# Second half of a vision tower on one Trainium2 core: normalised rows a slot ahead, polynomials before the low halves, first values behind the scores

### What is the reference?

```python
def polymax(x):
    x_lin = jnp.where((x >= -100.0) & (x <= 0), x, 0.0)
    lin = jnp.where((x >= -100.0) & (x <= 0), -0.01 * x_lin + 1.0, 0.0)
    poly = jnp.where(x > 0, jnp.where(x > 0, x, 0.0) ** 2 + 1.0, 0.0)
    return (poly + lin) / 1000.0

def _L1_attn_ref(x, W_attn, W_proj):          # 16 heads of 16
    q, k, v = split_heads(x @ W_attn)
    att = jnp.einsum('bhid,bhjd->bhij', q, k) * (1.0 / math.sqrt(hd))
    att = polymax(jnp.where(causal, att, -jnp.inf))
    y = jnp.einsum('bhij,bhjd->bhid', att, v)
    return merge_heads(y) @ W_proj

def _ternary_linear(x, w):                    # ternary weights, rows divided by their rms
    alpha = jnp.mean(jnp.abs(w))
    w_q = jnp.sign(w) * (jnp.abs(w) > 0.5 * alpha)
    rms = jnp.sqrt(jnp.sum(x * x, axis=-1, keepdims=True)) / jnp.sqrt(d)
    return jnp.einsum('bsd,fd->bsf', x / (rms + 1e-08), w_q)

h = tokens(x)
h = h + attention_0(layernorm(h))
h = h + routed_ffn(layernorm(h))
h = h + _L1_attn_ref(layernorm(h), W_attn, W_proj)
h = h + _ternary_linear(gelu(_ternary_linear(layernorm(h), w_up)), w_down)
```

### What does the change do?

In VectorE's stream the statistics (`stats3`) and `minus_mean3` of slot g+2 are made in the middle of slot g, in the place of those of slot g+1 at its start; the power on GpSimd and the rows on ScalarE (`a_norm3`) move along, and slot 0 makes those of slot 1 as well. In slot 5 they come at a later place, behind the last routed work, and slots 6 and 7 make none (`ahead=False`). VectorE does both polynomials of slot g+1 (tiles 0 and 1) ahead of all low halves of slot g, where they stood between and behind them, and `v_x3T` goes ahead of the weighted one-hots. TensorE does the values of tiles 0 and 1 right behind the scores, ahead of the down-projection and Gram sums of the slot before. Hunks that only repeat the calls with `ahead=False` for other engines are left out.

```diff
--- before.py
+++ after.py
@@ -777,13 +777,14 @@
                         if f == NF - 1:
                             m.then_inc(dn_mm, 1)
 
-            def slot_B(g, prev, nxt, routed=None):
+            def slot_B(g, prev, nxt, routed=None, ahead=True):
                 B2_scores(g, 2)
                 if not prev:
                     routed_count()
                 B2_scores(g, 3)
                 if prev:
                     pe.wait_ge(g_ok, NF * g)
+                    B2_values(g, 0)
                     for t in (0, 1):
                         down_part(g - 1, t, G_hi, True)
                     for f in range(NF):
@@ -796,7 +797,7 @@
                     pe.wait_ge(tabT_ok, 2)
                     pe.wait_ge(tab_lo_ok, 1)
                     pe.wait_ge(racc_ok, 1)
-                B2_values(g, 0)
+                    B2_values(g, 0)
                 if nxt:
                     pe.wait_ge(lin_ok, 3 * g + 3)
                     for c in range(C):
@@ -863,8 +864,8 @@
             with pe.Fori(2, LAST - 2) as i:
                 slot_B(i, True, True, routed="batch")
             slot_B(LAST - 2, True, True, routed="last")
-            slot_B(LAST - 1, True, True)
-            slot_B(LAST, True, False)
+            slot_B(LAST - 1, True, True, ahead=False)
+            slot_B(LAST, True, False, ahead=False)
             B3_down_last(LAST)
 
 
@@ -1060,12 +1061,12 @@
                         g_high(g, f - 1)
                 g_high(g, NF - 1)
 
-            def slot_B(g, prev, nxt, routed=None):
+            def slot_B(g, prev, nxt, routed=None, ahead=True):
                 for t in (2, 3):
                     relus(g, t)
                     quads(g, t)
                     lins(g, t)
-                if nxt:
+                if not prev:
                     a_norm3(g + 1)
                 a_turned(g, 0)
                 if nxt:
@@ -1076,10 +1077,14 @@
                     a_B1_k(g + 1)
                     a_B1_q(g + 1)
                 a_turned(g, 1)
+                if ahead and routed != "last":
+                    a_norm3(g + 2)
                 if nxt:
                     a_B1_v(g + 1, 0)
                 if routed in ("first", "batch"):
                     routed_tanh(g, 0)
+                if routed == "last":
+                    a_norm3(g + 2)
                 a_B3_x(g)
                 if nxt:
                     a_B1_v(g + 1, 1)
@@ -1164,6 +1169,7 @@
                 p_bias(i + 1)
             p_rstd(ve3_ok, 1, ve, rstd, rstd3_ok)
             p_rstd(ve2_ok, SLOTS, ve2, rstd2, rstd2_ok)
+            p_rstd(ve3_ok, 2, ve, rstd, rstd3_ok)
 
 
             def p_ln4(g, pair):
@@ -1176,21 +1182,23 @@
                 pool.wait_ge(msq_ok, TILES * g + TILES)
                 pool.tensor_tensor(rg[:, :], msq[:, :], phalf[:, :], ALU.pow).then_inc(rg_ok, 1)
 
-            def slot_B(g, prev, nxt, routed=None):
-                if nxt:
-                    p_rstd(ve3_ok, g + 2, ve, rstd, rstd3_ok)
+            def slot_B(g, prev, nxt, routed=None, ahead=True):
                 if prev:
                     p_rg(g - 1)
                 p_ln4(g, 0)
+                if ahead and routed != "last":
+                    p_rstd(ve3_ok, g + 3, ve, rstd, rstd3_ok)
                 p_ln4(g, 1)
+                if routed == "last":
+                    p_rstd(ve3_ok, g + 3, ve, rstd, rstd3_ok)
 
             slot_B(0, False, True)
             slot_B(1, True, True, routed="first")
             with pool.Fori(2, LAST - 2) as i:
                 slot_B(i, True, True, routed="batch")
             slot_B(LAST - 2, True, True, routed="last")
-            slot_B(LAST - 1, True, True)
-            slot_B(LAST, True, False)
+            slot_B(LAST - 1, True, True, ahead=False)
+            slot_B(LAST, True, False, ahead=False)
             p_rg(LAST)
 
 
@@ -1753,15 +1761,17 @@
             def stats3(g):
                 stats(g, st, mv, ve, ve3_st, ve3_mv, ve3_ok)
 
-            def slot_B(g, prev, nxt, routed=None):
-                if nxt:
-                    stats3(g + 1)
+            def slot_B(g, prev, nxt, routed=None, ahead=True):
                 if prev:
                     mean_squares(g - 1)
-                if nxt:
+                else:
+                    stats3(g + 1)
                     minus_mean3(g + 1)
                 if routed in ("batch", "last"):
                     silus(g - 1)
+                if nxt:
+                    v_x3T(g + 1)
+                if routed in ("batch", "last"):
                     weighted_hots(g)
                 projected(g, 0, 5)
                 if routed == "batch":
@@ -1770,9 +1780,6 @@
                     one_hots(g - 1)
                 if prev:
                     one_over_rms(g - 1)
-                if nxt:
-                    v_x3T(g + 1)
-                if prev:
                     ffn_out(g - 1)
                 poly(g, 2)
                 poly(g, 3)
@@ -1780,8 +1787,12 @@
                 if routed in ("batch", "last"):
                     sums_in(g)
                 norm4(g, 0)
+                if ahead and routed != "last":
+                    stats3(g + 2)
                 projected(g, 1, 4)
                 stats4(g, 1)
+                if ahead and routed != "last":
+                    minus_mean3(g + 2)
                 if routed == "last":
                     gated_sums()
                 if routed in ("first", "batch"):
@@ -1791,17 +1802,18 @@
                     gates_in(g, (1,))
                 elif routed:
                     routed_rows_in()
+                if routed == "last":
+                    stats3(g + 2)
+                    minus_mean3(g + 2)
                 v_x4T(g)
                 if nxt:
                     v_quads(g + 1, 0)
                     v_quads(g + 1, 1)
                     v_lin(g + 1)
-                g_parts(g, 0, 4)
                 if nxt:
                     poly(g + 1, 0)
-                g_parts(g, 4, NF)
-                if nxt:
                     poly(g + 1, 1)
+                g_parts(g, 0, NF)
 
 
             setup_B()
```

### What did one profiled run look like?

The page is one execution under the profiler, slowest core; times in us unless marked ns, Lnnn a source line. Parts: engine busy times, 40 slices in busy tenths (PEclk is TensorE's granted clock), DMA queues, the critical chain, the costliest instruction groups (busy, mean ns, idle before and its releaser), DMA issues.

```text
span 828.7 us, 26974 instructions
## 1 busy us (share of the span) xinstructions
PE 703.1 (85%) x11581; PEld 495.5 (60%) x11581; DVE 617.9 (75%) x1393; ACT 428.4 (52%) x653; POOL 85.5 (10%) x76
## 2 busy tenths in 40 slices
PE   5878999999999999947756889899898989888766
PEld 4565766667676767634454556575566656465534
DVE  6676979787888888786595578968877786677543
ACT  4535454555555554544214575938566493656413
POOL 0100212121212020100000000000000000000000
PEclk9889999999999999977865999999998999999959
DMA  9034202020202002000000000000000000000000
GB/s 320 20 127 131 78 0 76 0 76 0 76 0 76 0 0 103 3 1 1 1 1 2 2 3 28 3 27 2 25 0 0 25 2 27 2 28 2 27 3 27
DMA packets 8546, 27.40 MB, mean 33 GB/s; under 512 B 3616, under 2 KB 4384, under 8 KB 6944
## 3 DMA queue, kind: packets, MB, share of 16 engines
q1 hardware_dynamic: 8480, 26.42, 8.8%
HBM read 22.22 MB, written 4.19 MB: 32 GB/s over the span
## 4 chain that ended last, share of the span: by engine, by line
PE 42%; issue 22%; DVE 21%; ACT 9%; POOL 2%; SPq 2%; DMA 1%; DVEq 0%; POOLq 0%; ACTq 0%
PE PS L378 7%; PE PS L327 6%; PE PS L389 5%; PE PS L488 4%; PE PS L717 3%; PE PS L368 3%; PE PS L477 3%; PE PS L432 3%; DVE mx L1343 3%; DVE Pm L1349 3%; PE PS L763 2%; PE PS L443 2%; SPq L307 2%; DMA work<-in_x 1%; PE PS L345 1%
## 5 line engine op out<-in xcount | busy, mean ns | idle before, releaser
L368 PE MATMUL PS<-ident_s,xn 128*128 128x128 f32 x256 | 50.3, 311 | 33.5 <-DVE xn L1264 16.5
L919 ACT ACTIVATE PT<-PS 128x512 f32<-128x512 f32 x64 | 36.7, 596 | 70.1 <-PE PS L477 70.1
L730 PE MATMUL PS<-xT,wqkv_h 128*128 128x512 f16 x256 | 63.1, 391 | 5.7 <-ACT w_s L1055 4.2
L368 PEld LDWEIGHTS PS<-ident_s,xn 128*128 128x128 f32 x256 | 32.0, 150 | 46.8 <-DVE xn L1264 15.5
L327 PE MATMUL PS<-tokW_h,w_s 128*128 128x256 f16 x504 | 58.5, 273 | 0.0
L912 ACT ACTIVATE Pm<-Pm 128x1024 f32<-128x1024 f32 x32 | 33.1, 1054 | 46.8 <-DVE Pm L1349 46.8
L327 PEld LDWEIGHTS PS<-tokW_h,w_s 128*128 128x128 f16 x504 | 48.7, 98 | 5.8
L443 PE MATMUL PS<-kM,qT 32*64 32x128 f32 x2048 | 50.2, 285 | 0.0
L378 PE MATMUL PS<-xT,wat_h 128*128 128x512 f16 x192 | 46.2, 400 | 4.5 <-DVE xT L1652 4.5
L730 PEld LDWEIGHTS PS<-xT,wqkv_h 128*128 128x128 f16 x256 | 22.6, 100 | 44.1 <-ACT w_s L1055 17.7
L1252 DVE BATCH_NORM_STATS2 st<-H 128x6 f32 (+1 forms) x128 | 46.3, 414 | 2.5
(11 more groups left out here) (250 smaller groups left out, 1610.9 us busy)
## 6 DMA issues: line engine op xcount, KB each, us to landing
work<-in_x SPq DMA_DIRECT2D x7, 1536.0 KB, 6.3
out<-H SPq DMA_DIRECT2D x8, 512.0 KB, 2.6
w_s<-in_w SPq DMA_DIRECT2D x3, 1024.0 KB, 6.9
work<-in_x SPq DMA_DIRECT2D x3, 512.0 KB, 5.7
wup_s<-in_wup SPq DMA_DIRECT2D x1, 1024.0 KB, 6.4
wdn_s<-in_wdn SPq DMA_DIRECT2D x1, 1024.0 KB, 8.4
w_s<-in_tokW SPq DMA_DIRECT2D x3, 256.0 KB, 4.1
wup_s<-in_wqkv SPq DMA_DIRECT2D x1, 768.0 KB, 7.7
```

The source lines that it names most:

```text
L368: m = pe.transpose(PS[:, bank, t * P:(t + 1) * P], xn[:, t, c * P:(c + 1) * P], ident_s[:, :])
L730: m = pe.matmul(PS[:, UP_BANKS[f % 3], :], wup_h[:, c, f * P:(f + 1) * P], part[:, c, :], start=(k == 0), stop=(k == 2 * C - 1))
```

### How long did it take before?

| | |
|---|---|
| Time, median of 3 runs | 833.44 us (833.27 to 834.65) |
| Profiled execution: time, span | 830.7 us, 828.7 us |
| TensorE matmul busy | 703.1 us (85% of the span) |
| VectorE busy | 617.9 us (75%) |
| ScalarE busy | 428.4 us (52%) |
| GpSimd busy | 85.5 us (10%) |
| Mean granted TensorE clock | 0.926 |
| Share of the chain that ended last | TensorE 42%, issue 22%, VectorE 21%, ScalarE 9% |

### Faster or slower?

| | before | after |
|---|---|---|
| Time, median of 4 runs | 833.54 us (833.27 to 834.65) | 812.43 us (810.23 to 813.9) |
| Profiled execution: time, span | 830.7 us, 828.7 us | 813.9 us, 811.8 us |
| TensorE matmul busy | 703.1 us | 691.7 us |
| VectorE busy, ScalarE busy | 617.9 us, 428.4 us | 616.6 us, 425.7 us |
| Mean granted TensorE clock | 0.926 | 0.928 |

TensorE did the same 11581 matmuls in 11.4 us less busy time; 6.6 us of that lie in the transposes (L368: 50.3 us before, 43.7 after), which before came one by one as the rows got ready.

What follows compares the result with a forecast made beforehand. The prediction took TensorE to set the pace in the second half. Six slots at 2.0 less 0.3 us give 10 us, the last slot 1 us: 833.4 - 11 = 822.5 us as written, range 814 to 831.

Steps and rivals of the forecast that it cites:

- TensorE's waits were what could be won: Second half: TensorE sets the pace, busy 40.59 of 46 us, so its own idle time is what can be won.
- The price of the wait: TensorE's wait for ScalarE's normalised rows, ahead of the next slot's transposes: about 2.0 us a slot, in six slots.
- the 9.9 us: TensorE's total wait for ScalarE's normalised rows from 540 to 810 us, taken as five slots of about 2.0 us each.
- making the rows ahead takes the whole wait off the path: Statistics, power and rows made a slot ahead: all of that chain leaves the path to the transposes, about 2.0 us a slot.
- What the new order was for: Values ahead of low-half products keep TensorE fed while VectorE makes low halves; VectorE spends 8.7 us of waits on polynomials.
- the sum: Six slots at 2.0 less 0.3 us give 10 us, the last slot may give 1 us more: 11 us in all.
- The give-back of 0.3 us a slot: ScalarE's 2.08 us of rows ahead of the next values' copy, which gates the last transposes: 0.3 us a slot returns as delay.
- For the last slot 1 us: Last slot: the early first values may give 1 us more.

### Why was the prediction wrong: right direction, half the size?

Forecast was 822.5 us in 814 to 831; measured were 812.43 us, 2.4% under the kernel before. (833.4 less 11 is 822.4, a slip that changes nothing.)

**The main cause of the gain** is that TensorE no longer stands idle ahead of the transposes of the next slot, so that it does these in one go and keeps its full clock behind them. From slot 2 to slot 5 the profile gives 15.8 of its 16.9 us in three steps, 5.3 us each. In the step from slot 3 to slot 4 (4.7 us) the way to the start of the transposes got 2.5 us shorter, the transposes with their small waits 1.7 us, and the projection's stretch 0.9 us; 0.4 us came back further on. About 1.0 of the 1.7 us is waiting too, as the rows came one by one: in slots 1 and 6 of the kernel before, where the granted clock stayed at 1.00, the transposes took 1.98 us up to the projection, against 0.93 us after the change. So, as an estimate from these rows, this step had about 3.5 us of waiting and 1.5 us of slower clock in it, and the three steps together about 10 and 6 us.

**That TensorE's waits were what could be won** held: VectorE's busy time fell by only 1.3 us, and where 8 matmuls were put into the idle time of each slot with no dependency changed, the kernel ran 0.56% faster.

**The price of the wait** (2.0 us a slot, taken from the idle time alone) is the term that was mis-sized; with the 0.3 us taken off it stood for 1.7 us a slot, where slots 2 to 5 gave 5.3 us each. First, the 9.9 us were shared among five slots, but lay in four, slots 3 to 6 (2.9, 2.7, 2.5 and 1.8 us): the transposes of slot 2, at 536 us, are ahead of the stretch that was read. Second, of the 1.0 us that the transposes lost to rows coming one by one, only their small waits (0.17 to 0.33 us a slot) are in these idle times. Third, the clock was left out. In slots 2 to 5 of the kernel before, the granted clock went to 0.5 to 0.68 in the 4 us windows behind the wait, that is, largely to the lower of its two levels (1.2 GHz); the 8 projection matmuls took 2.83 to 3.62 us there and 1.89 us after the change. The trace before showed it: the projection took 3.30 us in slot 5 and 1.89 us in slot 6. With 8 filler matmuls in each of these waits the projection took 1.89 us in every one of slots 1 to 6, which shows that the idle time caused the lower clock. The Trainium skill, "TensorE: Matmul & The Clock Gate", section "HAM oscillation — how this bites in real kernels", tells of a kernel whose waits for DMA, longer than the waits here, throttle TensorE again and again so that each next stage starts slow. The trace agrees with that in slots 2 to 5, for waits on ScalarE; in slots 1 and 6 waits of 2.17 and 1.50 us left the clock at 1.00, so a wait does not always bring it down.

**That making the rows ahead takes the whole wait off the path** was wrong as a step. The transposes need two things: the rows, and two score banks that ScalarE has read for the last time. Before, in slot 3, that reading (`late`) ended at 584.22, and the instructions for the rows began at 584.39, so that the transpose's wait names the later one only:

```profile
583.21 1.01 ACT L1037 ACTIVATE late<-PS 128x1024 f32<-128x1024 f32 x1
584.39 2.08 ACT L993 ACTIVATE xn<-H,nm,rstd 128x256 f32 x4 [0.17 <-DVE nm L1641]
```

With the rows ahead and the old order of values and polynomials, 1.84 us of waiting were left and the gain was 0.83%; with the new order alone it was 0.97%. With the rows ahead and separate buffers for tile 3, which free the banks without any new order, it was 2.13%; with these buffers alone 0.08%, no difference that can be measured. Two gates that open one behind the other: opening the second alone gave nothing, the first alone a third. The weight load of the first transpose in slot 5 of the kernel before did name the second gate, beside the matmul's own wait of 2.17 us for the rows:

```profile
683.38 0.14 PEld L368 LDWEIGHTS PS<-ident_s,xn 128*128 128x128 f32 x1 [2.30 <-ACT late L1037]
```

**What the new order was for** was told differently: that it feeds TensorE while the low halves are made. With the rows ahead, freeing the banks without it brought most of the gain (2.13 of 2.4%), so what it does above all is to bring the polynomial of tile 1 forward, which lets ScalarE read the scores of tile 3 and free the banks; and VectorE, with polynomials in its waits, reaches its next work 0.85 us sooner. Without the rows ahead the order does more than free the banks (0.97% against 0.08% with the buffers alone), and no run moves the values or the polynomials by themselves. With the new order alone, 3.3 of the profile's 9.6 us came from slot 6 on, where the sum had 1 us.

**The give-back of 0.3 us a slot** was about right in slots 2 to 4 only: there the last transposes wait 1.1 us for the copy behind the moved rows, where they waited 0.46 us for their own rows, and 0.4 us of the step from slot 3 to 4 were lost there. In slots 0 and 1 the same wait is 4.77 and 1.66 us, where those for their own rows had been 2.34 and 0.35 us, and the way from the projection of tiles 2 and 3 to the end of these transposes got 2.8 and 1.1 us longer. In slot 0 ScalarE stood idle for 6.17 us, until the means for the rows were made, with the copy behind them.

**Not in the sum:** in slot 0 TensorE had waited 2.07 us for the low halves of the transposed rows, and the 24 matmuls behind that wait took 7.03 us; these low halves now stand ahead of the addition of the projection, the wait is gone and the 24 matmuls take 5.34 us. No run tells this part of the edit from the moved rows. With the 2.8 us lost to the copy and the shorter wait in slot 1, the step from slot 0 to 1 gave 3.7 us. In slot 5 the rows of slot 7 stand ahead of the low halves for the up-projection, and TensorE waited 3.07 us for those, at a clock of 0.72 to 0.85 around it; that step lost 4.1 us. The wait does not explain the loss by itself: with the rows ahead and the old order it was 3.08 us, with and without the separate buffers, and the step took 50.46 and 49.72 us, against 49.89 us in the kernel before and 53.94 us in the kernel after. What the kernel after has besides is an idle time of 2.37 us in the Gram sums, for which the profile names no releaser, and 16 low-half matmuls of the down-projection behind it that take 3.52 us and not 1.92 us, at a granted clock of 0.59:

```profile
698.17 8.75 PE L730 MATMUL PS<-xT,wqkv_h 128*128 128x512 f16 x32 [3.07 <-DVE xT L1729]
...
715.82 0.23 PE L740 MATMUL PS<-work 128*32 128x64 f16 x3 [2.37 <-issue]
715.99 3.52 PE L751 MATMUL PS<-tokW_h,work 128*128 128x256 f16 x16
```

The cause of that idle time stays open. For the last slot 1 us was named, and its stretch gave 1.7 us.

### What carries over to other kernels?

Ahead of pricing a wait, ask what else the waiting instruction needs and when each of those is ready: if a second one opens only shortly before the first, taking the first away is worth little more than the difference (here 2.54 us of waiting became 1.84), and both must go. Count the slots that a total of waits covers before dividing it. And price idle time of TensorE with what runs behind it: compare the same group of matmuls in slots with and without the wait, and read the granted clock in windows of a few microseconds, not over a slot.

### What did the hardware show that was not expected?

Work that computes nothing made the kernel faster: 48 filler matmuls in 6 slots brought 0.56% (0.35 to 0.78%); in the windows at the first projection of slots 2 to 5 the granted clock was 0.96 to 1.00 where it had been 0.50 to 0.68. And the length of a wait does not tell what the clock does behind it. In the kernel before, 2.17 us in slot 1 left the clock at 1.00, 2.17 us in slot 5 was followed by 0.57, and 0.84 us in slot 2 by 0.57 as well:

```profile
494.00:498.00 4.00, 4.00 (x33) 3.46 (x32) 2.57 (x5) 0.31 (x1) 0.00 (x0) 1.00 0.01 4
...
538.00:542.00 4.00, 4.00 (x16) 3.09 (x15) 1.19 (x1) 1.21 (x3) 0.00 (x0) 0.57 0.00 0
...
685.00:689.00 4.00, 4.00 (x15) 3.31 (x14) 1.16 (x1) 1.36 (x3) 0.00 (x0) 0.57 0.02 4
```
